# Second-norm rows from a transposed tile, and a new order of small loads, GpSimd work and closing sums

**Profiler page.** How to read it: one execution, slowest core, us unless ns; L and a number is a source line. 1 busy time by engine, 2 the same in 40 slices (tenths; PEclk the granted TensorE clock), 3 DMA queues, 4 the chain that set the end, 5 groups by cost and what they waited for, 6 DMA issues and landing times.

```text
span 387.9 us, 7085 instructions
## 1 busy us (share of the span) xinstructions
PE 295.2 (76%) x2496; PEld 217.9 (56%) x2496; DVE 251.4 (65%) x924; ACT 133.4 (34%) x368; POOL 134.0 (35%) x162
## 2 busy tenths in 40 slices
PE   3499889989088989789789875269999989207754
PEld 3385777867067868567668664135555545006643
DVE  3757374889139989789698779944555545007764
ACT  4322314332504364542644524612444445200000
POOL 6220035230035214143051253047777777710000
PEclk9689998999578999899889967556999999757999
DMA  5950659999901405005114000015899982159992
GB/s 158 352 184 2 236 124 288 344 288 311 334 9 41 164 35 203 3 35 203 36 42 162 35 2 35 34 37 131 199 304 276 278 238 78 48 221 423 417 391 84
DMA packets 52707, 65.82 MB, mean 170 GB/s; under 512 B 4446, under 2 KB 47568, under 8 KB 52672
## 3 DMA queue, kind: packets, MB, share of 16 engines
q1 hardware_dynamic: 34224, 42.66, 35.4%
q10 hardware_dynamic: 15376, 15.47, 11.4%
q0 software_dynamic: 3072, 7.25, 7.3%
HBM read 46.03 MB, written 21.53 MB: 174 GB/s over the span
## 4 chain that ended last, share of the span: by engine, by line
issue 25%; PE 23%; DVE 19%; DMA 14%; SPq 9%; POOL 8%; ACT 1%; POOLq 1%; DVEq 0%
DMA egu<-y_dram 7%; PE ps_s L1458 6%; SPq L333 3%; SPq L334 2%; SPq L332 2%; DMA decay<-h_dram,tok_ix 2%; PE ps_o L1471 2%; PE ps_c L1471 2%; POOL rstd L423 2%; PE ps_b L1447 2%; POOL y_dram L505 2%; PE ps_s L1465 2%; DVE g_top L883 2%; PE ps_a L1282 1%; PE ps_b L1484 1%
## 5 line engine op out<-in xcount | busy, mean ns | idle before, releaser
L423 POOL TENSOR_TENSOR rstd<-ve,half_exp 128x2 f32<-128x2 f32 x15 | 11.1, 737 | 102.0 <-DVE ve L698 102.0
L865 DVE TENSOR_TENSOR scm<-ps_s,decay 128x2048 f32<-128x2048 f32 x16 | 36.6, 2290 | 13.5 <-PE ps_s L1301 13.5
L1282 PE MATMUL ps_a<-w_gated,oT 128*128 128x256 f32 x64 | 22.1, 505 | 19.9 <-POOL w_gated L444 14.6
L1122 DVE TENSOR_TENSOR egu<-egu 128x1536 f32<-128x1536 f32 x8 | 14.1, 1757 | 27.3 <-DMA egu<-y_dram 27.3
L1484 PE MATMUL ps_a<-egu,ident 128*128 128x256 f32 x48 | 13.0, 427 | 22.3 <-DVE egu L1122 22.3
L1458 PE MATMUL ps_s<-egu,x 128*64 128x192 f32 x256 | 29.9, 356 | 0.0
L569 ACT ACTIVATE h_both<-rise,place 128x128 bf16<-128x128 f32 x91 | 27.4, 401 | 5.4 <-DVE place L975 5.4
L1282 PEld LDWEIGHTS ps_a<-w_gated,oT 128*128 128x128 f32 x64 | 15.1, 247 | 23.7 <-POOL w_gated L444 15.0
L525 ACT ACTIVATE oT<-ps_o 128x512 f32<-128x512 f32 x8 | 4.8, 598 | 60.3 <-PE ps_o L1322 60.3
L444 POOL TENSOR_TENSOR w_gated<-w_proj,mod_b 128x512 f32<-128x512 f32 x8 | 10.1, 1268 | 40.9 <-DMA mod_b<-mod_dram 20.5
L1484 PEld LDWEIGHTS ps_a<-egu,ident 128*128 128x128 f32 x48 | 10.0, 215 | 25.5 <-issue 19.2
(11 more groups left out here) (249 smaller groups left out, 734.8 us busy)
## 6 DMA issues: line engine op xcount, KB each, us to landing
y_dram<-y_zeros ACTq DMA_DIRECT2D x8, 1536.0 KB, 5.8
egu<-y_dram SPq DMA_DIRECT2D x16, 768.0 KB, 10.6
egu<-in_L_ffn_w_gate SPq DMA_DIRECT2D x16, 384.0 KB, 9.6
egu<-in_L_ffn_w_up SPq DMA_DIRECT2D x16, 384.0 KB, 10.3
ed<-in_L_ffn_w_down SPq DMA_DIRECT2D x16, 384.0 KB, 11.4
mod_b<-mod_dram SPq DMA_DIRECT2D x8, 384.0 KB, 3.4
h_dram<-h2row SPq DMA_DIRECT2D x8, 320.0 KB, 2.3
pre<-in_L_attn_x SPq DMA_DIRECT2D x8, 256.0 KB, 6.0
```

The source lines that it names most:

```text
L423: g.tensor_tensor(out_, in_, half_exp[:, which], ALU.pow).then_inc(S[done], 1)
L865: v.tensor_tensor(scm[:].rearrange("p r j q t -> p (r j q t)"), ps_s[:].rearrange("p r n -> p (r n)"), decay[:].rearrange("p r j q t -> p ...
L1282: last = mm.matmul(ps_a[:, C * i:C * i + C], oT[:, i, k], w_gated[:, k], start=(k == 0), stop=(k == KC - 1))
```

**Starting point.**

| What | Before |
|---|---|
| time, median of 3 runs | 389.45 us |
| time of the profiled execution | 389.67 us |
| its span | 387.9 us |
| TensorE busy | 295.2 us (76%) |
| VectorE busy | 251.4 us (65%) |
| ScalarE busy | 133.4 us (34%) |
| GpSimd busy | 134.0 us (35%) |
| chain that ended last | issue 25%, PE 23%, DVE 19%, DMA 14%, SPq 9%, POOL 8% |
| mean granted TensorE clock | 0.872 of full speed |

**Computes.**

```python
h = layernorm(x) * (1 + sc_a[:, None]) + sh_a[:, None]
x = x + g_a[:, None] * attention(h)                      # ternary qkv and proj weights, 16 heads, chunks of 128
h2 = layernorm(x) * (1 + sc_f[:, None]) + sh_f[:, None]   # the second norm
scores = sigmoid(h2 @ gate_w); ids = grouped_topk(scores + bias)   # 4 of 8 groups, then 6 experts
buf[e, slot] = h2[token]                                 # at most CAP = 48 tokens of an expert
y = (silu(buf @ w_gate) * (buf @ w_up)) @ w_down
out = x + g_f * (sum_j weight_j * y_j + shared_expert(h2))
```

**Patch.**

- h2row is no longer made by GpSimd. TensorE transposes h2T back (rows_back) into a bank of ps_s, and ScalarE copies that to h2row (rows_out).
- Only the gate row (ga_row, 256 values instead of 768) is broadcast. SyncE issues it for batches 2 to 7 when the gated projection weights of batch b-2 are ready, and two weight quads after it in each turn, instead of all nine quads ahead of the first.
- GpSimd makes w_gated after the second tile's scores, which is when VectorE multiplies the mask, and the powers move in its order.
- VectorE takes the first norm's statistics one step earlier, and the shared expert and other parts of the step in another order.
- Gathers and scatters move 112 (SLOTS + CAP) of 128 partitions.
- The sums of the last batch are done, loaded for and stored by token tile.

The diff, with context lines cut:

```diff
@@ -29,6 +29,7 @@
 PAIRS = E // 2
+USED = SLOTS + CAP
 RING = 18
@@ -117,7 +118,7 @@
-        mod_b = [sb(f"mod_b{i}", [P, 3, C]) for i in range(2)]
+        ga_row = [sb(f"ga_row{i}", [P, C]) for i in range(2)]
         pre = sb("pre", [P, B * NT, C])
@@ -235,6 +236,7 @@
         ysum = [ps_a, ps_b]
+        ylast = [ps_b, ps_c]
         e_dn = [ps_c[:, 0:C], ps_o[:, 0:C]]
@@ -242,6 +244,9 @@
             return ps_s[:, 3] if b == B - 1 else ps_s[:, 2]
+        def rows_bank(b):
+            return ps_s[:, 0] if b == B - 1 else ps_s[:, 3]
@@ -251,7 +256,7 @@
         mk pv o_taken os_done f5 f_ready proj_done attn_ready wp_ready ln2_ve ln2_rstd
-        z2_ready h2_mul h2_ready h2t_done h2T_ready lg_done lg_exp r1 selbf_ready w_step w_ready
+        z2_ready rows_done h2_ready h2t_done h2T_ready lg_done lg_exp r1 selbf_ready w_step w_ready
         carry_ready gu_done sg_exp sg1 sh_ready dn_done ws_ready pre_ready pos_done slots_ready hot_ready ramp_ready inv_done picks_added
@@ -316,8 +321,7 @@
             def load_mod(b):
-                sp.dma_start(mod_b[b % 2][:].rearrange("p a c -> p (a c)"),
-                             spread(mod_dram[b, 0:3 * C], 0, P)).then_inc(S[f"ld_modb{b % 2}"], 16)
+                sp.dma_start(ga_row[b % 2][:], spread(mod_dram[b, 0:C], 0, P)).then_inc(S[f"ld_modb{b % 2}"], 16)
@@ -333,15 +337,15 @@
-            for r in range(QUADS):
-                load_quad(r, r)
             def store_h2(b):
...
             for b in range(2, B):
-                sp.wait_ge(S["h2_ready"], b - 1)
+                sp.wait_ge(S["wp_ready"], b - 1)
                 load_mod(b)
+                for r in range(2 * (b - 2), min(2 * (b - 1), QUADS)):
+                    load_quad(r, r)
                 store_h2(b - 2)
@@ -356,8 +360,8 @@
                 for i in range(NT):
-                    sp.dma_start(y_in[b % YBUF][:, i].rearrange("p j c -> p (j c)"), y_v[NT * b + i]
-                                 ).then_inc(S[f"ld_quad{b % YBUF}"], 16)
+                    landed = S[f"ld_modb{i}"] if b == B - 1 else S[f"ld_quad{b % YBUF}"]
+                    sp.dma_start(y_in[b % YBUF][:, i].rearrange("p j c -> p (j c)"), y_v[NT * b + i]).then_inc(landed, 16)
@@ -426,22 +430,12 @@
-            def norm2_rows(b):
-                pool.wait_ge(S["z2_ready"], b + 1)
-                pool.wait_ge(S[f"ld_modb{b % 2}"], 16 * (b // 2 + 1))
-                seen(pool, S[f"st_h{b % HBUF}"], 16 * (b // HBUF))
-                rows = h2row[b % HBUF][:, :, 0:C]
-                g.tensor_tensor(rows, z2[:], spread(mod_b[b % 2][:, 2], 1, NT), ALU.mult).then_inc(S["h2_mul"], 1)
-                pool.wait_ge(S["h2_mul"], b + 1)
-                g.tensor_tensor(rows, rows, spread(mod_b[b % 2][:, 1], 1, NT), ALU.add).then_inc(S["h2_ready"], 1)
             def gate_proj(b):
...
                 seen(pool, S["proj_done"], b)
-                g.tensor_tensor(w_gated[:], w_proj[:], spread(mod_b[b % 2][:, 0], 1, KC), ALU.mult).then_inc(S["wp_ready"], 1)
+                g.tensor_tensor(w_gated[:], w_proj[:], spread(ga_row[b % 2][:], 1, KC), ALU.mult).then_inc(S["wp_ready"], 1)
@@ -460,19 +454,20 @@
-                if s < B - 1:
-                    power(rstd1[:], ve1[:], 0, "ln1_ve", "ln1_rstd", s + 2)
-                if s >= 1:
+                if s == 0:
+                    power(rstd1[:], ve1[:], 0, "ln1_ve", "ln1_rstd", 2)
+                else:
                     power(fac[:], fin[:], 0, "f5", "f_ready", s)
...
                 g.tensor_tensor(q_lam[:], qT[:, :, T:2 * T], lam_q[:], ALU.mult).then_inc(S["qlam_ready"], 1)
-                if s >= 1:
-                    power(rstd2[:], ve2[:], 0, "ln2_ve", "ln2_rstd", s)
-                    norm2_rows(s - 1)
+                pool.wait_ge(S["sc"], 2 * s + 2)
                 gate_proj(s)
...
                     gate_shared(s - 1)
+                    power(rstd2[:], ve2[:], 0, "ln2_ve", "ln2_rstd", s)
+                if s < B - 2:
+                    power(rstd1[:], ve1[:], 0, "ln1_ve", "ln1_rstd", s + 3)
@@ -481,7 +476,6 @@
             power(rstd2[:], ve2[:], 0, "ln2_ve", "ln2_rstd", B)
-            norm2_rows(B - 1)
             gate_shared(B - 1)
@@ -495,15 +489,15 @@
                 seen(pool, S["wcol_ready"], q + 1 - XBUF)
-                g.indirect_dma_start(out=xr[q % XBUF], out_offset=None, in_=h2_dram,
-                                     in_offset=bass.IndirectOffsetOnAxis(ap=tok_ix[:, q:q + 1], axis=0),
+                g.indirect_dma_start(out=xr[q % XBUF][0:USED], out_offset=None, in_=h2_dram,
+                                     in_offset=bass.IndirectOffsetOnAxis(ap=tok_ix[0:USED, q:q + 1], axis=0),
                                      bounds_check=last_row, oob_is_err=False).then_inc(S[f"ld_xr{q % XBUF}"], 16)
...
                 pool.wait_ge(S["e_evac"], q + 1)
-                g.indirect_dma_start(out=y_dram, out_offset=bass.IndirectOffsetOnAxis(ap=y_ix[:, q:q + 1], axis=0),
-                                     in_=e_out[q % OBUF], in_offset=None, bounds_check=last_y,
+                g.indirect_dma_start(out=y_dram, out_offset=bass.IndirectOffsetOnAxis(ap=y_ix[0:USED, q:q + 1], axis=0),
+                                     in_=e_out[q % OBUF][0:USED], in_offset=None, bounds_check=last_y,
                                      oob_is_err=False).then_inc(S[f"st_put{q % OBUF // 2}"], 16)
@@ -582,6 +576,12 @@
                 a.activation(s_exp[:], gate_bank(b)[0:F, 0:N], ACT.Tanh, scale=0.5).then_inc(S["sg_exp"], 1)
+            def rows_out(b):
+                act.wait_ge(S["rows_done"], b + 1)
+                seen(act, S[f"st_h{b % HBUF}"], 16 * (b // HBUF))
+                copy(h2row[b % HBUF][:, :, 0:C], rows_bank(b).rearrange("p (i c) -> p i c", i=NT)).then_inc(S["h2_ready"], 1)
@@ -631,6 +631,8 @@
                     exponentials(s - 1)
+                if s >= 1:
+                    rows_out(s - 1)
                 if 1 <= s < B - 1:
@@ -644,6 +646,7 @@
             tanh_shared(B - 2)
+            rows_out(B - 1)
             ramps(B - 2, NT * TOPK)
@@ -669,10 +672,13 @@
-            for b in range(B):
+            for b in range(B - 1):
                 act.wait_ge(S["y_out"], b + 1)
                 a.dma_start(out_t[b], pre[:, NT * b:NT * b + NT]).then_inc(S["st_out"], 16)
-            act.wait_ge(S["st_out"], 16 * B)
+            for i in range(NT):
+                act.wait_ge(S["y_out"], B + i)
+                a.dma_start(out_t[B - 1][:, i], pre[:, NT * (B - 1) + i]).then_inc(S["st_out"], 16)
+            act.wait_ge(S["st_out"], 16 * (B - 1 + NT))
@@ -1020,17 +1026,15 @@
                     router_scores(s - 2)
-                if s < B - 1:
-                    norm1_stats(s + 1)
-                if s >= 2:
                     shared(s - 2)
-                if s >= 1:
-                    out_norms(s - 1, 1 - par)
-                if s >= 2:
                     router_choice(s - 2)
+                if s == 0:
+                    norm1_stats(1)
                 rms(s, par)
...
                     norm1_apply(1)
+                else:
+                    out_norms(s - 1, 1 - par)
                 mask(s, 0)
@@ -1042,19 +1046,19 @@
                     residual(s - 1, 1 - par)
-                if 1 <= s < B - 1:
-                    norm1_apply(s + 1)
-                if s >= 1:
+                    if s < B - 1:
+                        norm1_apply(s + 1)
                     norm2_apply(s - 1, 1 - par)
+                if s < B - 2:
+                    norm1_stats(s + 2)
+                if 2 <= s < B - 1:
+                    shared_out(s - 2, par)
                 if s >= 3:
...
                     slots(s - 2)
-                    if s < B - 1:
-                        shared_out(s - 2, par)
             def norm2_apply(b, par):
-                seen(dve, S["h2_mul"], b)
                 seen(dve, S["h2t_done"], b)
@@ -1122,15 +1126,30 @@
             half_sums(0)
-            for b in range(B):
-                if b + 1 < B:
+            def last_half(i):
+                y = y_in[(B - 1) % YBUF]
+                dve.wait_ge(S[f"ld_modb{i}"], 16 * (B // 2) + 16)
+                v.tensor_tensor(y[:, i, 0:3], y[:, i, 0:3], y[:, i, 3:6], ALU.add).then_inc(S["y_half"], 1)
+            for b in range(B - 1):
+                if b + 2 < B:
                     half_sums(b + 1)
+                else:
+                    last_half(0)
+                    last_half(1)
                 dve.wait_ge(S["y_sum"], b + 1)
...
                                 ALU.add).then_inc(S["y_out"], 1)
+            for i in range(NT):
+                row = pre[:, NT * (B - 1) + i]
+                dve.wait_ge(S["y_sum"], B + i)
+                v.tensor_tensor(z2[:, i], ylast[i][:, 0:C], gb_all[:, B - 1], ALU.mult).then_inc(S["y_gb"], 1)
+                dve.wait_ge(S["y_gb"], B + i)
+                v.tensor_tensor(row, z2[:, i], row, ALU.add).then_inc(S["y_out"], 1)
@@ -1291,6 +1310,7 @@
                     seen(pe, S["sh_ready"], b - 1)
```

(18 more changed lines are left out.)

**Effect.** Change in run time: -7.3%.

The kernel after took 361.42 us (median of 10 runs, 359.06 to 369.39), the kernel before 390.45 us (10 runs). The ratio is 0.927, with a 95% interval of 0.922 to 0.932: 29 us faster. The forecast was 358 us.

A forecast was written before the change was run, and what follows sets the result against it. Bound in turn by TensorE and VectorE (batch steps), GpSimd's indirect transfers (expert pairs), and loads with a short chain (end). Terms of 11.7, 9, 3, 4 and 3 us sum to 31 us, from 389.5 to 358 us; range 345 to 371.

The forecast's parts named there:

- The rows of batch 2 ahead of the weights: Before batch 2's projection: mod_b rows queued ahead of the weight loads take back all 11.7 us of TensorE's idle time.
- The rows moved off GpSimd: Second norm's rows made by TensorE: VectorE's small operations stop stretching, 1.5 us net a step over six steps, 9 us.
- The last projection no longer behind the rows: Last projection: no 2.36 us wait for w_gated behind the second norm's rows; with less delay around it, 3 us.
- 112 of 128 rows: The 64 indirect transfers: fewer rows save 10 us at most, nothing if the cost is fixed; counted as 4 us.
- The closing sums by tile: After the last load: the 1.76 us half sum over both tiles, done by tile, makes the closing chain about 3 us shorter.
- the strongest objection: Transposes and ScalarE copy stretch every step by 2 us, weights reach pairs late: about 385 us; chance within 2%, 0.05.

**Why the sum was right and one of its steps was not.**

The main cause of the 29 us is the order in which SyncE's, GpSimd's and VectorE's work is issued, not where the rows of the second norm are made. Two edits are enough for most of it. With only the order of the loads changed in the kernel before, the time fell from 389.9 to 381.1 us. With GpSimd's gate products (w_gated and the gated weights of the shared expert) moved beside VectorE's mask (the scores times the decay mask) as well, it fell to 367.7 us: 22 of the 29 us, while GpSimd still made the rows. VectorE's new order, the shorter transfers and the sums by tile brought 361.9 us, still with the rows on GpSimd, and the whole change measured 361.4 us.

The share of the gate products holds for VectorE's old order. With the whole change but the rows made by GpSimd and the gate products left right behind them, the ratio to the kernel before was 0.943, as with the new loads and the moved gate products alone, and at the same granted clock the steps were about as long as with the gate products moved (24.35 and 24.34 us at 0.93, 22.67 us in both at 1.00). So either VectorE's new order or the new place of the gate products frees the steps; VectorE's order was not tried by itself.

In the kernel before, SyncE issued the rows of batch 2 late, and w_gated ran beside VectorE's place, an operation on 12 values of each partition (timeline: start, duration, engine, line, operation):

```profile
96.61 1.75 SPq L319 DMA_DIRECT2D mod_b<-mod_dram  x1
...
106.59 1.26 POOL L444 TENSOR_TENSOR w_gated<-w_proj,mod_b 128x512 f32<-128x512 f32 x1 [20.39 <-issue]
...
165.81 2.29 DVE L865 TENSOR_TENSOR scm<-ps_s,decay 128x2048 f32<-128x2048 f32 x1 [0.94 <-PE ps_s L1301]
...
170.26 0.74 DVE L704 TENSOR_SCALAR z<-x,mv,rstd 128x256 f32<-128x256 f32 x2 [0.36 <-POOL rstd L423]
...
173.69 1.27 POOL L444 TENSOR_TENSOR w_gated<-w_proj,mod_b 128x512 f32<-128x512 f32 x1
173.79 1.19 DVE L975 SCALAR_TENSOR_TENSOR place<-pair_key,key_top 128x12 f32<-128x12 f32 x1
```

- **The rows of batch 2 ahead of the weights, 11.7 us.** The mechanism was right: SyncE issued these rows behind 27 weight loads, at 96.61 us, they landed 9.9 us later, and that held up w_gated and with it TensorE's projection. The size was a little off: the new order of the loads by itself gave 8.8 us, and step 3 shrank by 9.9 us to 26.3 us, the length of its neighbours. With the wait of 11.7 us gone, TensorE waits 2.3 us in that step for VectorE's k_lam (the keys times their decay), for which it did not wait there before.
- **The rows moved off GpSimd, 9 us in the steps: this step failed.** The forecast saw rightly that VectorE's small operations stretch while GpSimd runs (carry, a 128x64 addition, 0.96 instead of 0.18 us), but put it down to the rows alone. In the kernel before, w_gated and the gated shared weights ran right behind the rows, beside VectorE's next small operations: w_gated starts at 173.69 us, and place takes 1.19 us instead of 0.17 us. Moving the rows alone, on top of the order of loads, made no difference that could be measured (ratio 0.976 against 0.981), as w_gated then collided with z, the normalised tile that TensorE transposes (2.01 instead of 0.74 us). Putting the rows back on GpSimd in the kernel after made none either (361.9 against 361.4 us): the steps lose TensorE's transposes, 0.4 us a step at a granted clock of 1.00, and the stretch behind the last step, up to the first indirect transfer, grows by 2.2 us. The gain that the forecast booked here came from the new orders: with VectorE's old order, the gate products' new place gave 13.5 us and cut TensorE's wait for k_lam from up to 2.4 us to at most 0.9 us, and over steps 4 to 7 4.7 of the 7.7 us that it saved there were TensorE's same work done at a higher granted clock.
- **The last projection no longer behind the rows, 3 us.** Right in size: moving the gate products, on top of the order of loads, shortened the stretch behind the last step from 36.0 to 33.1 us. The further 2.2 us, to 30.9 us, come with the rows' move, and are the one place where it pays.
- **112 of 128 rows, 4 us.** Too large: the transfers took 82.0 instead of 84.1 us. An eighth fewer rows shortened one by 0.03 of 1.31 us, so almost all of it is a cost of each transfer and not of each row.
- **The closing sums by tile, 3 us.** Right: from the last half sum to the end of the span 6.0 instead of 8.7 us. This and the transfers are read from the traces; neither was tried by itself.

So the sum of 31 us came close to the measured 29 us in part by luck: 13.5 us from the gate products stood in for the 12 us that were booked on the rows and the last projection, and the loads (8.8 instead of 11.7 us) and the transfers (2.1 instead of 4 us) gave less. The transposes and the copy never became the loss that the strongest objection feared: 0.4 us a step, and with the weights spread over the steps the indirect transfers of the pairs kept their 84.1 us.

The Trainium skill, "SBUF — State Buffer", section "Who interferes with whom", says that a VectorE instruction with at most one SBUF input, outside the two-port modes, does not contend with GpSimd, while one with two SBUF inputs contends with a GpSimd instruction that reads SBUF. The traces agree: the mask, from PSUM and one SBUF tile, took 2.29 us with w_gated beside it and 2.28 to 2.29 us without, while place and carry, with two SBUF inputs, took up to 1.19 and 0.96 us instead of 0.17 and 0.18 us beside GpSimd's products, which read SBUF. Two operations with one tile as input stretched as well, the one in front of place (0.73 instead of 0.17 us) and z (2.01 instead of 0.74 us); by that rule they would have to be in a two-port mode, and no trace here shows the mode.

**What to carry to other kernels.**

When one engine's operations stretch, list everything that the other engine runs in that window before crediting one of them; taking one piece away may only bring the next piece into collision. Place a helper engine's work beside operations that don't share its path (here the mask, 2.29 us with and without it) rather than moving the work to a third engine. And queue a small transfer that something waits for ahead of a batch of large ones.

**What the runs showed of the hardware.**

- An indirect transfer of 128 rows took GpSimd 1.32 us from one start to the next, one of 112 rows 1.29 us.
- The same 233 multiplications of a step kept TensorE busy for 22.7 to 22.9 us at a granted clock of 0.93 to 0.94 and for 21.1 to 21.2 us at 1.00. Kernels in which TensorE waited less had more steps at 1.00 (of steps 3 to 7, in one trace each: none in the kernel before and with the new order of loads alone, three with the gate products moved as well), but the kernel after alternated between 0.93 and 1.00 from step to step with the same work; what decides that stays open.
- A VectorE operation on 12 elements of each partition took 1.19 us instead of 0.17 us beside GpSimd. In the kernel before it began at 173.79 us, 0.1 us after w_gated, and ended at 174.98 us, when w_gated ended (173.69 + 1.27 = 174.96): it lasted as long as GpSimd's instruction did.
